# Packed keys and queries transposed by DMA instead of TensorE, in a gated cross-attention and mixture-of-experts kernel

### What is the reference?

```python
def reference(x, ctx_2048, g_xattn, g_ffn, Wq, Wk, Wv, router_w, w_gate_up, w_down, shared_gate_up, shared_down):
    # x (16, 100, 512), ctx_2048 (16, 361, 512), 32 heads of 16
    x = x + tanh(g_xattn[0]) * cross_attention(layernorm(x), ctx_2048)
    x = x + tanh(g_ffn[0]) * moe(layernorm(x))          # 8 experts, top 1, and a shared expert

def cross_attention(x, context):
    q, k_raw, v_raw = x @ Wq.T, context @ Wk.T, context @ Wv.T
    kv = concatenate([k_raw, v_raw], -1).reshape(b, m, 32, 16, 2)
    q, k = rmsnorm(q by heads), rmsnorm(kv[..., 0])     # over the 16 of a head
    attn = softmax(q @ k.T * 16 ** -0.5)
    return attn @ kv[..., 1]
```

### What was edited?

SyncE issues one transposing DMA from SBUF to SBUF for each packed tile, as soon as its low part is packed. It replaces TensorE's transposes of the tile and ScalarE's copies of the result. The queries are padded from 100 to 112 rows. SyncE's context loads, stores and first weight loads are put into the order of the slots, between the transposes.

```diff
-        k.q_pack = buf("q_pack", [N, 2, H, HW], F16)
+        k.q_pack = buf("q_pack", [k.NQ16, 2, H, HW], F16)
-        k.qT = [buf(f"qT{i}", [P, 2, H // GH, N], F16) for i in range(2)]
+        k.qT = [buf(f"qT{i}", [P, 2, H // GH, k.NQ16], F16) for i in range(2)]
...
-def pe_turn_pack(k, PE, w, b, t, half):
-    w.wait_ge(k.ident16_made, 1)
-    rows, pack = (P, k.k_pack[t]) if t < k.NMT else (k.N, k.q_pack)
-    w.wait_ge(k.pack_low, 4 * b + PLACE[t] + 1)
-    wait_turn_bank(k, w, ("pack", b, t, half))
-    blocks = k.H // GH
-    heads = (pack[:] if t < k.NMT else pack[:, half]).rearrange("p (a g) c -> p a (g c)", g=GH)
-    for a in range(blocks):
-        turned = PE.transpose(turned_pack(k)[:, a, 0:rows], heads[0:rows, a, :], k.ident16[0:rows, 0:rows])
-    turned.then_inc(k.pack_turned, 1)
...
-    w.wait_ge(k.kt_copied, 5 * b + 3 + t)
+    w.wait_ge(k.pack_turned[k.NMT], 16 * (b + 1))
+    w.wait_ge(k.pack_turned[t], 16 * (b + 1))
...
-    w.wait_ge(k.pack_turned, 5 * (b - 1) + PACK_T_AT[t] + len(PACK_T_SLOTS[t]))
+    w.wait_ge(k.pack_turned[t], 16 * b)
...
-def act_copy_pack(k, A, w, b, t, half):
-    psum = turned_pack(k)
-    w.wait_ge(k.pack_turned, 5 * b + PACK_T_AT[t] + half + 1)
-    w.wait_ge(k.scored, 6 * (b - 1))
-    if t < k.NMT:
-        dst = k.kT[b % 2][:, :, P * t:P * t + P]
-    else:
-        dst, psum = k.qT[b % 2][:, half], psum[:, :, 0:k.N]
-    A.activation(dst.bitcast(F32), psum.bitcast(F32), ACT.Copy).then_inc(k.kt_copied, 1)
...
+def sp_turn_pack(k, SP, w, b, t):
+
+    w.wait_ge(k.pack_low, 4 * b + PLACE[t] + 1)
+    w.wait_ge(k.scored, 6 * (b - 1))
+    if t < k.NMT:
+        src, dst = k.k_pack[t][:].rearrange("p h c -> p (h c)"), k.kT[b % 2][:, :, P * t:P * t + P]
+    else:
+        src, dst = k.q_pack[:].rearrange("p s h c -> p (s h c)"), k.qT[b % 2][:].rearrange("p s a n -> p (s a) n")
+    SP.dma_start(dst, src, transpose=True).then_inc(k.pack_turned[t], 16)
...
-    for b in range(2, k.B):
-        if b >= 2 * CT and b % CT == 0:
-            sp_store_x1(k, SP, w, b // CT - 2)
-        sp_load_context(k, SP, w, b)
-    sp_store_x1(k, SP, w, k.NCH - 2)
-
-    w.wait_ge(k.projected, 7 * k.B)
-    w.wait_ge(k.summed, 4 * k.B)
-    w.wait_ge(k.scaled, 4 * k.B)
-    for part in range(2):
-        sp_load_part(k, k.first, SP, w, part)
+    for s in range(k.first_slot, k.last_slot):
+        for b, j in preparing(k, s):
+            for t in range(4):
+                if j == PACK_LOW_SLOTS[t]:
+                    sp_turn_pack(k, SP, w, b, t)
+            if j == SRC_SLOTS[3] + 2 and b + 2 < k.B:
+                sp_load_context(k, SP, w, b + 2)
+        for c in range(k.NCH - 1):
+            if s == 24 * CT * (c + 1) + 20:
+                sp_store_x1(k, SP, w, c)
+        if s == ROUTE_SLOT - 2:
+
+            w.wait_ge(k.projected, 7 * k.B)
+            w.wait_ge(k.summed, 4 * k.B)
+            w.wait_ge(k.scaled, 4 * k.B)
+            for part in range(2):
+                sp_load_part(k, k.first, SP, w, part)
```

More of the change, by code:

```diff
@@ L52 @@
 PACK_LOW_SLOTS = (20, 25, 33, 24)
-PACK_T_SLOTS = ((23,), (31,), (35,), (27, 29))
-PACK_T_AT = (0, 3, 4, 1)
 PV_SLOT = 2
@@ L125, in lay_out @@
     k.ident32 = sb("ident32", [P, P], F32)
-    k.ident16 = sb("ident16", [P, P], F16)
     k.gates = sb("gates", [P, 2], F32)
@@ L224, in lay_out_semaphores @@
     k.x1_out, k.x1_back = ([sem(f"x1_{n}{c}") for c in range(k.NCH)] for n in ("out", "back"))
-    k.gates_ready, k.ident32_made, k.ident16_made, k.constants_made = (
-        sem(n) for n in ("gates_ready", "ident32_made", "ident16_made", "constants_made"))
+    k.gates_ready, k.ident32_made, k.constants_made = (
+        sem(n) for n in ("gates_ready", "ident32_made", "constants_made"))
     k.w_high, k.w_low = (sem(n) for n in ("w_high", "w_low"))
@@ L236, in lay_out_semaphores @@
     k.rms_v, k.scaled = (sem(n) for n in ("rms_v", "scaled"))
-    k.pack_high, k.pack_low, k.pack_turned, k.kt_copied = (
-        sem(n) for n in ("pack_high", "pack_low", "pack_turned", "kt_copied"))
+    k.pack_high, k.pack_low = (sem(n) for n in ("pack_high", "pack_low"))
+    k.pack_turned = [sem(f"pack_turned{t}") for t in range(4)]
     k.scored, k.exped, k.weighted, k.outs_cleared, k.outs_taken, k.out_turned, k.finish_v, k.x1_made = (
@@ L310, in turn_order @@
             order += [("src", b)] if j == SRC_SLOTS[2] else []
-            order += [("pack", b, t, half) for t in range(4) for half in range(len(PACK_T_SLOTS[t]))
-                      if j == PACK_T_SLOTS[t][half]]
         for b, i in scoring(k, s):
@@ L341, in pe_attention @@
                     pe_project(k, PE, w, b, n)
[L342 to L345, removed]
         for b, i in scoring(k, s):
@@ L365, in wait_turn_bank @@
             w.wait_ge(k.src_low, 4 * at[0] + 3)
-        elif kind == "out":
+        else:
             w.wait_ge(k.finish_v, 4 * at[0] + 2 * at[1] + 2)
-        else:
-            w.wait_ge(k.kt_copied, 5 * at[0] + PACK_T_AT[at[1]] + at[2] + 1)
 def pe_turn_source(k, PE, w, b):
@@ L402, in pe_project @@
         product.then_inc(k.projected, 1)
-def pe_turn_pack(k, PE, w, b, t, half):
-    w.wait_ge(k.ident16_made, 1)
-    rows, pack = (P, k.k_pack[t]) if t < k.NMT else (k.N, k.q_pack)
-    w.wait_ge(k.pack_low, 4 * b + PLACE[t] + 1)
-    wait_turn_bank(k, w, ("pack", b, t, half))
-    blocks = k.H // GH
-    heads = (pack[:] if t < k.NMT else pack[:, half]).rearrange("p (a g) c -> p a (g c)", g=GH)
-    for a in range(blocks):
-        turned = PE.transpose(turned_pack(k)[:, a, 0:rows], heads[0:rows, a, :], k.ident16[0:rows, 0:rows])
-    turned.then_inc(k.pack_turned, 1)
-def turned_pack(k):
-    return k.bank[0][:].bitcast(F16).rearrange("p (a r) -> p a r", a=k.H // GH)
 def pe_scores(k, PE, w, s):
@@ L433, in pe_scores @@
                 product = PE.matmul(k.score_banks[:, j, k.N * r:k.N * r + k.N],
-                                    k.kT[b % 2][rows, block, P * t:P * t + P], k.qT[b % 2][rows, part, block, :],
+                                    k.kT[b % 2][rows, block, P * t:P * t + P], k.qT[b % 2][rows, part, block, 0:k.N],
                                     start=(part == 0), stop=(part == 1))
@@ L494, in act_attention @@
                     act_pack_high(k, A, w, b, t)
-                for half in range(len(PACK_T_SLOTS[t])):
-                    if j == PACK_T_SLOTS[t][half] + 1:
-                        act_copy_pack(k, A, w, b, t, half)
         for b, i in scoring(k, s):
@@ L577, in pack_views @@
         return k.rows_of(t), k.k_raw[:, t, :], pack[:].unsqueeze(2)[:, :, :, 0:HD], pack[:, :, HD:HW]
-    pack = k.q_pack[:, 0].rearrange("p h (s d) -> p h s d", s=2)
-    return k.N, k.q_raw, pack, k.q_pack[:, 1, :, 0:HD]
+    pack = k.q_pack[0:k.N, 0].rearrange("p h (s d) -> p h s d", s=2)
+    return k.N, k.q_raw, pack, k.q_pack[0:k.N, 1, :, 0:HD]
 def normed_view(k, t):
@@ L630, in dve_attention @@
             w.wait_ge(k.ident32_made, 2)
-            V.tensor_copy(k.ident16[:], k.ident32[:]).then_inc(k.ident16_made, 1)
         if s == prep_start(0) + 16:
@@ L1626, in build_program @@
     k.NMT = -(-k.M // P)
+    k.NQ16 = -(-k.N // 16) * 16
     k.rows_of = lambda t: min(P, k.M - P * t) if t < k.NMT else k.N
```

### What did one profiled run look like?

How to read it: one execution, slowest core, us unless ns; L and a number is a source line. 1 busy time by engine, 2 the same in 40 slices (tenths; PEclk the granted TensorE clock), 3 DMA queues, 4 the chain that set the end, 5 groups by cost and what they waited for, 6 DMA issues and landing times. The chain is left out here.

```text
span 1069.8 us, 26813 instructions
## 1 busy us (share of the span) xinstructions
PE 1029.4 (96%) x11609; PEld 850.2 (79%) x11609; DVE 659.1 (62%) x1612; ACT 569.9 (53%) x865; POOL 100.8 (9%) x115
## 2 busy tenths in 40 slices
PE   6899999999999999999779999999999999999997
PEld 5677777777777777777568889999989999999996
DVE  6677775766556576575656643434456766676673
ACT  4576667776667776667633221212135555555552
POOL 1000000000000000000132230000101212133111
PEclk9999999999999999999779999999999999999999
DMA  7200000100001000100125230101248767777662
GB/s 255 70 30 30 29 30 30 33 29 30 30 30 61 2 29 31 43 19 2 44 59 192 81 106 20 40 21 40 66 136 248 232 217 222 232 237 231 214 201 72
DMA packets 64750, 99.68 MB, mean 93 GB/s; under 512 B 5558, under 2 KB 43446, under 8 KB 64628
## 3 DMA queue, kind: packets, MB, share of 16 engines
q1 hardware_dynamic: 55204, 78.18, 23.7%
q0 software_dynamic: 6544, 16.46, 5.1%
q10 hardware_dynamic: 2880, 3.29, 0.9%
HBM read 85.52 MB, written 13.56 MB: 93 GB/s over the span
## 5 line engine op out<-in xcount | busy, mean ns | idle before, releaser
L400 PE MATMUL bank<-arena_f32r 128*128 128x512 f32 (+2 forms) x1344 | 353.5, 407 | 9.5 <-DVE arena_f32r L731 9.3
L400 PEld LDWEIGHTS bank<-arena_f32r 128*128 128x128 f32 (+2 forms) x1344 | 232.0, 182 | 72.2 <-DVE arena_f32r L688 9.9
L609 ACT ACTIVATE probs<-score_banks 128x1600 f32<-128x1600 f32 x96 | 144.7, 1507 | 67.2 <-PE score_banks L433 67.2
L1227 ACT ACTIVATE hT_hi<-arena_f 128x224 fp32r<-128x224 f32 (+2 forms) x96 | 42.3, 440 | 166.7 <-DVE arena_f L1234 166.7
L1209 PE MATMUL bank<-arena_f32r 128*128 128x224 f32 (+1 forms) x672 | 92.8, 297 | 0.8 <-DVE heads_out L790 0.8
L1209 PEld LDWEIGHTS bank<-arena_f32r 128*128 128x128 f32 x672 | 90.4, 194 | 2.3 <-DVE heads_out L790 1.2
L1234 DVE TENSOR_TENSOR arena_f<-bank,arena_f 128x224 f32<-128x224 f32 (+2 forms) x96 | 43.1, 449 | 78.1 <-PE bank L1209 78.1
L448 PE MATMUL bank<-probs,values 128*17 128x100 f32 (+1 forms) x3072 | 86.5, 254 | 3.6 <-ACT probs L609 3.5
L448 PEld LDWEIGHTS bank<-probs,values 128*17 128x17 f32 (+1 forms) x3072 | 63.7, 99 | 28.2 <-issue 22.3
L1209 PE MATMUL bank<-arena_f32r,wgate_hi 128*128 128x224 f32 (+1 forms) x416 | 78.1, 285 | 0.0
L1209 PE MATMUL bank<-arena_f32r,wup_hi 128*128 128x224 f32 (+1 forms) x416 | 77.7, 285 | 0.0
(11 more groups left out here) (175 smaller groups left out, 1805.6 us busy)
## 6 DMA issues: line engine op xcount, KB each, us to landing
arena_f<-L_ffn_w_gate_up SPq DMA_DIRECT2D x32, 512.0 KB, 4.3
w_raw<-L_ffn_w_gate_up SPq DMA_DIRECT2D x32, 512.0 KB, 4.3
arena_f<-ctx SPq DMA_DIRECT2D x15, 722.0 KB, 4.2
w_raw<-L_ffn_w_down SPq DMA_DIRECT2D x16, 512.0 KB, 4.9
arena_f<-L_ffn_w_down SPq DMA_DIRECT2D x16, 512.0 KB, 3.9
x_rows<-x_all SPq DMA_DIRECT2D x4, 800.0 KB
gated_rows<-arena_f POOLq DMA_DIRECT2D x16, 200.0 KB, 3.6
x_all<-x_rows POOLq DMA_DIRECT2D x4, 768.0 KB, 6.4
```

The lines of the kernel that those rows point to most:

```text
L400: product = PE.matmul(bank[0:rows, :], k.srcT[PLACE[t] % 2][a][:, j, 0:rows], weight, start=(m == 0), stop=(m == 11))
L609: A.activation(k.probs[n % 2][:], k.score_banks[:, :, 0:GH * k.N].rearrange("p j (r n) -> p j r n", r=GH), ACT.Exp, scale=float(HD) ** -0. ...
L1227: A.activation(k.hT[it % 2][0][:, j, 0:width], k.hidden[j][:, 0:width], ACT.Copy).then_inc(r.h_high, 1)
```

### How fast was the old version?

| | |
|---|---|
| time, median of 3 runs | 1072.3 us (1069.13 to 1077.3) |
| profiled execution | 1071.79 us, span 1069.8 us |
| TensorE matmuls busy | 1029.4 us (96%) |
| TensorE weight loads busy | 850.2 us (79%) |
| VectorE busy | 659.1 us (62%) |
| ScalarE busy | 569.9 us (53%) |
| GpSimd busy | 100.8 us (9%) |
| score matmuls, first and last start | 45.5 us, 550.5 us |

### What did the forecast say?

The prediction took TensorE to bound the attention stage: 1072.3 us, less 35.5 us of transposes over sixteen items, plus 5 us given back at the stage's end, gave 1042 us, with a range of 1028 to 1230 us.

### Faster or slower?

Faster: a run takes 3.4% less time than it did.

The changed kernel takes 1038.17 us by the median of 4 runs (1033.09 to 1039.58), beside 1074.64 us for the kernel before on the same chip (four runs, the three given ahead of the forecast among them): a ratio of 0.9658, with a 95% interval of 0.9603 to 0.9714. It is faster, by 36.5 us.

A forecast was written before the change was run, and what follows sets the result against it.

The forecast's parts named there:

- TensorE's stream sets the length of an item: Attention stage: TensorE busy 95.36 of 96.00 us in three items, so what leaves its stream shortens each item.
- ScalarE's share does not count: Attention stage: ScalarE has 66.98 us of work in 96.00 us, so removing its five copies an item gains nothing.
- 2.2 us an item: TensorE's transposes leaving: three key groups at 0.43 us, two query groups at 0.35 us, plus 0.23 us of idle.
- half of the context load's rate: Queries' transposing DMA: at half the plain load's some 170 GB/s, 448 KB take 5 us and fit before the scores.
- 7.7 us of room: Queries' landing, the tightest: packing ends about 261.8 us and the scores needing it start at 269.50 us.
- slow side of the range: Whole kernel: up to 1230 us, wide because no row prices the transposing DMA; slower by over 1% given 0.32.
- The forecast's other way out: Transposing DMAs at about 28 GB/s take 43 us an item, TensorE waits, kernel near 1250 us; slower by over 1%: 0.32.
- gave back 5 us there: End of attention: no projections cover a landing and the last key transpose queues behind two 512 KB weight loads; 5 us lost.
- 35.5 us: All sixteen items: total gain from the transposes and the idle time leaving TensorE's stream.

### Why was the prediction right, and where its terms were off?

The forecast was 1042 us, faster, within 1028 to 1230 us; the kernel took 1038.17 us.

**What bounds the kernel.** The forecast said that TensorE's stream sets the length of an item, so that what leaves it is gained and what leaves ScalarE is not. That is the cause, and it was shown. With TensorE's forty transposes an item put back as work that nobody reads, while ScalarE's copies stayed out and SyncE's queue kept its new order, the kernel took 1075.14 us, 1.0039 of the kernel before, and fourteen items took 449.30 us beside 449.29 before. In the changed kernel they take 412.95 us. With ScalarE's five copies put back alone the kernel stayed at 1042.27 us. That ScalarE's share does not count holds only in part: with the copies back the fourteen items took 418.55 us, so about 5.6 of the 36.3 us gained there need the copies gone as well.

**The size of the gain.** The forecast was 2.2 us an item, from the distance of each transpose group's start to that of the next group. It was 32.09 - 29.50 = 2.59 us, 36.3 us over the fourteen items. The groups cost more than these distances. Four groups of fourteen projections in one item were cut or followed by transposes; from their first projection to the value matmuls behind them, in TensorE's timeline before and after (start, us, line, operation; most rows between them left out):

```profile
253.57 3.51 PE L400 MATMUL bank<-arena_f32r 128*105 128x512 f32 x14
257.47 0.88 PE L448 MATMUL bank<-probs,values 128*17 128x100 f32 x32
258.75 2.83 PE L400 MATMUL bank<-arena_f32r 128*128 128x512 f32 x11
263.04 0.88 PE L448 MATMUL bank<-probs,values 128*17 128x100 f32 x32
264.31 1.19 PE L400 MATMUL bank<-arena_f32r 128*128 128x512 f32 x4
268.69 0.88 PE L448 MATMUL bank<-probs,values 105*17 105x100 f32 x32
270.31 2.77 PE L400 MATMUL bank<-arena_f32r 128*128 128x512 f32 x11
272.92 0.62 PE L413 MATMUL bank<-ident,k_pack 128*128 128x128 f16 x8
273.35 0.95 PE L400 MATMUL bank<-arena_f32r 128*128 128x512 f32 x3
274.23 0.88 PE L448 MATMUL bank<-probs,values 128*17 128x100 f32 x32
```

```profile
235.65 3.51 PE L390 MATMUL bank<-arena_f32r 128*105 128x512 f32 x14
239.09 0.88 PE L423 MATMUL bank<-probs,values 128*17 128x100 f32 x32
240.36 3.47 PE L390 MATMUL bank<-arena_f32r 128*128 128x512 f32 x14
243.86 0.88 PE L423 MATMUL bank<-probs,values 128*17 128x100 f32 x32
245.14 3.51 PE L390 MATMUL bank<-arena_f32r 128*128 128x512 f32 x14
248.58 0.88 PE L423 MATMUL bank<-probs,values 105*17 105x100 f32 x32
250.19 3.43 PE L390 MATMUL bank<-arena_f32r 128*128 128x512 f32 x14
253.56 0.88 PE L423 MATMUL bank<-probs,values 128*17 128x100 f32 x32
```

They take 3.90, 4.29, 4.38 and 3.92 us before and 3.44, 3.50, 3.44 and 3.37 us after, so the five transposing groups were worth 0.46 + 0.79 + 0.94 + 0.55 = 2.74 us in this item, where the forecast's prices give 0.43 + 0.58 + 0.78 + 0.43 = 2.22 us. Nearly all of the difference lies in the three that were cut. In the last, eleven projections take 2.61 us (270.31 to 272.92) and three 0.88 us (273.35 to 274.23), together 3.49 us. The same fourteen in one piece take 3.37 us after the change (250.19 to 253.56). So this cut cost 0.12 us beyond its transposes. Read from the start of the work in front of a cut to the end of the work behind it, the whole price shows; the distance between two starts leaves part of it out.

**The DMAs.** The forecast took half of the context load's rate, 5 us for the queries, and 7.7 us of room between their packing and the scores. The landing was right: 5.1 us. The room was over-sized: 5.63 us from issue to the scores. The work that covers the landing is TensorE's own, and that is what became shorter: three of the transposing groups stood in this room (0.35 + 0.35 + 0.43 us). Most of the rest are three projections (0.88 us) that came behind the packing before and come ahead of it now. The margin left is 0.5 us.

The start of this room was misread too. The queries' DMA waits for a count of three packed tiles, and the queries are the second; the DMA leaves when the next key tile is packed, not when they are. VectorE's two packings of this item in the changed kernel:

```profile
241.47 0.69 DVE L735 TENSOR_TENSOR q_pack<-normed,q_pack 100x512 f16<-100x512 f32 x1 [0.73 <-ACT q_pack L563]
243.05 0.68 DVE L735 TENSOR_TENSOR k_pack<-normed,k_pack 128x512 f16<-128x512 f32 x1
```

The queries are ready at 242.16 us and their DMA is issued at 243.76 us. Before, TensorE's transposes of the queries waited for that key tile in the same way. No run moved this wait, so what the 1.6 us are worth is not shown.

With every transpose issued twice TensorE waited 15.5 us for them in fourteen items and was busy 7.7 us longer there, at a granted clock of 0.98, and the kernel took 1058.21 us. So the slow side of the range was nearer than the forecast's room let one think. The forecast's other way out, a sixth of the context load's rate (28 GB/s), did not happen: 256 KB landed in 3.0 us and 448 KB in 5.1 us. The Trainium skill, page Advanced Engine Details and Errata, section X-Bar Transpose (TRN2), says that transposing DMAs are as fast as regular ones on this chip. The landings here don't agree at these sizes: 448 KB from SBUF to SBUF in 5.1 us is half the rate of the context load's 722 KB in 4.2 us.

**The end of the stage.** The forecast gave back 5 us there, because the last key transpose stands behind two 512 KB weight loads. The stretch grew by 6.1 us although 48 transposes had left it, some 2.7 us by the forecast's own price, so like for like the term was 8.8 us and not 5. The reason failed in part: in this stretch TensorE waits for no key transpose, but it waits longer for the router's weights, whose load SyncE issues behind that transpose, 32.2 us into the stretch instead of 30.0 us. The longest waits of TensorE for exponentials and for DMAs there, in the changed kernel:

```profile
PE bank L423 <- ACT probs L570: 8.4, 4, 3.6
PE bank L826 <- DMA arena_f<-L_ffn_router_w: 4.6, 1, 4.6
```

Before, these two are 3.5 and 2.7 us. Busy time over the same stretch, before and after:

```profile
494.78:556.76 61.98, 48.07 (x966) 37.43 (x962) 32.62 (x106) 35.53 (x47) 10.89 (x21) 0.85 0.11 34
```

```profile
456.61:524.67 68.06, 49.53 (x918) 38.39 (x914) 32.76 (x107) 32.63 (x41) 10.43 (x21) 0.74 0.23 53
```

TensorE has 48 matmuls fewer and is busy longer, 49.53 against 48.07 us, at a granted clock of 0.74 against 0.85: more of the stretch is at the lower level, after its waits. Behind a wait of 2.84 us for an exponential, for one, 32 value matmuls take 1.54 us that take 0.88 us at the full clock. The largest piece is at the very end: from the start of the last scores to their value matmuls 5.43 us, 2.48 us before. There one of the last two exponentials on ScalarE starts late: ScalarE was idle before it for 2.85 us in the changed kernel, 6.62 us with the router's load moved and 5.98 us with the copies put back, and the profile names no engine and no DMA that released it ("remote"). In the kernel before, in the one with TensorE's transposes put back and in the one with doubled DMAs no exponential has such a wait. What holds it stays open.

Those last two kernels show the rest of the end without the late exponential. Their waits for the router's load:

```profile
528.18 0.59 PE L856 MATMUL bank<-ident,arena_f 8*128 8x8 f32 x4 [5.05 <-DMA arena_f<-L_ffn_router_w]
516.60 0.59 PE L826 MATMUL bank<-ident,arena_f 8*128 8x8 f32 x4 [5.11 <-DMA arena_f<-L_ffn_router_w]
```

These are 2.4 us longer than before, and the stretches are 65.02 and 63.74 us, 3.0 and 1.8 us longer. In the three kernels with the late exponential they are 66.6 to 68.1 us. So the later router load goes with about 2 us of the end and the late exponential with most of the rest; these are single profiled executions, and no run isolates either. With the router's load alone issued 2.7 us sooner the stretch was still 66.58 us, with the longest wait ahead of its late exponential, and the time of 1033.42 us is not told apart from the changed kernel's.

**The sum.** The forecast priced all sixteen items alike. Of TensorE's 640 transposes 32 stood ahead of item 0's scores, 560 in the fourteen items and 48 in the stage's end, which splits its 35.5 us into 1.8, 31.1 and 2.7 us. In the traces the start gained 1.8 us (item 0's scores start at 43.66 us, after a wait of 2.73 us for the queries' transpose), the fourteen items gained 36.3 us, and the end lost 6.1 us where the forecast, with its 5 us given back, lost 2.3 us. So a gain that was 5.3 us too small and a loss that was 3.8 us too small offset each other: that the sum came within 4 us of the measured time is in part luck.

### What carries over to other kernels?

Where one engine fills its stage (446.62 of 449.29 us here), work moved off it to idle DMAs came back whole (35.6 us of busy time, 36.3 us of the stretch), as the landing fitted between the DMA's issue and the first read. Measure that room in the shortened schedule, not in the old one: 7.7 us became 5.63 us here, against a landing of 5.1 us; and look at what the issue itself waits for, 1.6 us here after the data were ready. Price a group that interrupts another by the whole stretch with and without it (2.59 us an item), not by its own rows (2.2 us).

### What did the runs show of the hardware that was not expected?

- Two transposing DMAs of 448 KB issued 1.5 us apart in one queue each land about 5.0 us after their issue, as a single one does (5.1 us); the DMA share over fourteen items was 0.57, beside 0.36 with single ones.
- The transposes move in small packets: packets under 512 B went from 5,558 to 85,430 in the whole execution, and bytes in SyncE's queue from 78.18 to 98.11 MB, which is 19.93 MB in 79,872 packets, some 250 B each.
- SyncE's own time for one of these instructions is 1.24 us (keys) or 1.48 us (queries), where a context load takes 0.33 us (medians). In the doubled run the queries' second DMA was issued 1.51 us behind the first.
